# A two-stage adapter kernel: stage 1 over four PSUM banks instead of two, half rows split apart from the y sums, stores in four pieces, weight sums on GpSimd

## The chip, the cores and the metric

One core of a Trainium2 chip runs the whole program. The metric is the time of one execution on the device in microseconds (us). Five engines work beside each other: TensorE (PE, matmuls; PEld is its weight load), VectorE (DVE), ScalarE (ACT), GpSimd (POOL) and SyncE (SP), which here only issues DMAs. Each works through its instructions in order and waits on semaphores for the others.

## The reference

For each of 8 batches with 256 tokens and width 1024, in fp32:

```
x = x + x @ weight[itok_B_1_14[b]].T                    # stage 1: one 1024x1024 adapter, chosen per batch
base   = x @ W.T                                        # stage 2
logits = x @ Wr.T (+ 5 at the expert itok_B_0_7[b])     # 8 experts, the best 2, softmax over those 2
h      = x @ A.T                                        # 8 experts x 16
out    = x + base + 2 * sum_e gate_e * (h_e @ B_e.T)
```

## The kernel before

Every fp32 operand is split into a high part (fp32r, a cast on ACT) and a low part (raw minus high, a subtraction on DVE), and each product is made of three fp32r products: high x high, high x low, low x high.

**Stage 1** of a batch computes y = x + x @ weight.T in 8 rows `o` of 128 output channels. A row needs two half rows of weight, m = 2o and 2o+1 (128x512 each, 256 KB). SP loads them (`load_a`), ACT casts them (`high_a`, L389), DVE makes the low part (`low_a`, L544). Half rows of batches 1 to 7 stand in a ring of `RING` = 6; the load of a half row waits until PE is done with the one six before it (`half_done`). In batch 0 the half rows from 6 on have places of their own (`early_raw`, in the space of T1 to T3). PE adds a row up in one PSUM bank (L810 to L815). DVE then adds x to it (`sum_y`: L560 in batches 0 to 2, L562 and L564 after, where the high and low x are one 512-wide matmul), ACT casts y (`high_y`), DVE makes its low part (`low_y`). The rows alternate between two banks, `CD + o % 2`, and PE may begin row o when the sum of row o-2 has been read.

**Stage 2** of batches 0 and 1 (`stage2_plain`) multiplies y with the 1024x1160 matrix (W, A and Wr beside each other, with an identity added to its diagonal so that + x comes for free). From batch 2 on (`stage2`, `PLAIN` = 2) it uses a Strassen-Winograd form with 7 block products in place of 8. For this it needs sums of the four 512x580 blocks of the matrix, T1 to T4, once: `sum_t(k)` for k = 0 to 3 makes three sums of 128x580, `sum_t4(k)` one. GpSimd adds the identity (`add_identity`, L353). SP loads T1 to T3's blocks after the stage 1 of batch 0, T4's in the stage 1 of batch 2. ACT and DVE then split them: T1 and T3 in the rows of batch 1, T2 and T4 around batch 2. `gates` makes the softmax over two experts out of small operations on DVE, `turn` transposes the gated h on PE, `low_hgT` splits it, `lora` multiplies it with B.

The order in each engine is the order of the code. What matters around the change: DVE in batch 0 stands before its first `sum_y` until the language ids have landed (`bias`, L764 and L769). After batch 0, DVE runs `low_a21`, `low_b`, `sum_t(0)`, `sum_t(1)`, `gates(0,0)`, six `low_a` of batch 1, a `low_x`, `gates(0,1)`, `low_hgT`. SP issues the store of the batch before in two goes of 512 KB between the half rows 6, 7 and 8.

Of the kernel before, what the change touches and what calls it, by code (L numbers as in the profile page):

```python
# [69 lines left out]
def build(nc, xT, adapter_ids, lang_ids, w_adapt, w_res, b_lora, out):  # L70
    with ExitStack() as ctx:
# [160 lines left out]
        def _(sp):  # L232
# [49 lines left out]
            def store(b, t):  # L282
                wait_evac(sp, b, 4 * t + 3)
                rows = slice(t * P, (t + 1) * P)
                sp.dma_start(out[b, rows, TURN:D], out_sb[:, t, AR:AR + D - TURN]).then_inc(stored[t], 16)
                sp.dma_start(out[b, rows, 0:TURN], out_sb[:, t, ROW - TURN:ROW]).then_inc(stored[t], 16)
# [25 lines left out]
            for b in range(1, NB):  # L312
                load_a(b, a_id, RING)
                store(b - 1, 0)
                load_a(b, a_id, RING + 1)
                load_a(b, a_id, RING + 2)
                store(b - 1, 1)
                for m in range(RING + 3, 2 * OT):
                    load_a(b, a_id, m)
                    if b == PLAIN and m < RING + 3 + KC:  # L320
                        load_t4(m - RING - 3)
                if b + 1 < NB:
                    a_id = a_next
                    for m in range(RING):
                        load_a(b + 1, a_id, m)
                    load_x(b + 1)
                    if b + 2 < NB:
                        a_next = adapter(b + 2)
            for t in range(NT):
                store(NB - 1, t)  # L330
# [5 lines left out]
        def _(pool):  # L336
# [17 lines left out]

            for k in range(K):
# [8 lines left out]

            for k in range(KC):
                pool.wait_ge(t4_in[k], 16)
                add_identity(T4, k + KC, 0, t4_diag)


        @block.scalar  # L370
        def _(act):
# [159 lines left out]
            for m in range(ASIS + 1, RING):  # L531
                high_a(0, m)
# [9 lines left out]
        def _(dve):  # L542
# [41 lines left out]

            def sum_t(k):

                t1, t2, t3 = (w_raw[op][:, k, 1, :] for op in (T1, T2, T3))
                dve.wait_ge(t_in[k], 80)
                dve.wait_ge(t_diag, 2 * k + 1)
                nc.vector.tensor_tensor(t3, t3, t1, ALU.subtract).then_inc(t_sum, 1)  # L590
                dve.wait_ge(t_sum, 3 * k + 1)
                nc.vector.tensor_tensor(t1, t1, t2, ALU.subtract).then_inc(t_sum, 1)
                dve.wait_ge(t_sum, 3 * k + 2)
                nc.vector.tensor_tensor(t2, t3, t2, ALU.add).then_inc(t_sum, 1)

            def sum_t4(k):

                dve.wait_ge(t4_in[k], 16)
                dve.wait_ge(t4_diag, min(k + 1, 2))
                dve.wait_ge(t_sum, 3 * k + 3)  # L600
                t4 = w_raw[T4][:, k, 1, :]
                nc.vector.tensor_tensor(t4, t4, w_raw[T2][:, k, 1, :], ALU.subtract).then_inc(t4_sum, 1)
# [157 lines left out]
            for m in range(ASIS + 1, RING):  # L760
                low_a(0, m)
            dve.wait_ge(consts, 4)
            dve.wait_ge(lang_in, 16)
            nc.vector.tensor_tensor(bias[:].rearrange("p (b e) -> p b e", b=NB),  # L764
                                    out_sb[:, 1, 0:NB * NE].rearrange("p (b e) -> p b e", b=NB),
# [204 lines left out]
```

## Time and profile before

| what | value |
| --- | --- |
| median of 3 runs | 435.19 us (434.33 to 436.7) |
| the profiled execution's own time | 435.04 us |
| its span, first to last instruction | 433.3 us |
| PE busy / PEld busy | 415.9 us (96%) / 383.0 us (88%) |
| DVE / ACT / POOL busy | 282.1 us (65%) / 174.8 us (40%) / 16.5 us (4%) |
| granted TensorE clock | 0.998 of full |
| DMA | 60.85 MB, mean 140 GB/s |

Matmuls overlap in the profile, and a matmul that starts after a wait is shown longer, so PE's busy share hides short waits. How fast PE works is read from the distance between the starts of matmuls, and from the busy time of the weight loads (PEld), which has gaps where PE waits. A batch of the later ones takes about 50 us: some 24 us of stage 1 and 26 us of stage 2.

### The profile page before, as it was taken

The page shows a single profiled execution, that of the slowest core. Times are in us where ns is not written, and L with a number is a line of the kernel's source. Part 1 is how long each engine was busy: PE and PEld are TensorE (multiplying, and loading weights), DVE is VectorE, ACT ScalarE, POOL GpSimd, SP SyncE. Part 2 cuts the span into 40 slices and gives each one's busy share as a digit, 9 for nine tenths or more (in the row PEclk, how much of TensorE's full clock was granted, in tenths as well). Part 3 has the DMA queues.
Part 4 walks back from the last instruction along what each step waited for, and adds up shares of the span by engine and source line. Part 5 has one row for each costly group of instructions (what it writes and reads, how often), then busy time and mean ns, then how long its engine had stood idle before and what let it go on. Part 6 is the DMA issues. An engine that isn't in the chain of part 4 may idle for free.

```text
span 433.3 us, 7571 instructions
## 1 busy us (share of the span) xinstructions
PE 415.9 (96%) x2822; PEld 383.0 (88%) x2822; DVE 282.1 (65%) x712; ACT 174.8 (40%) x378; POOL 16.5 (4%) x26
## 2 busy tenths in 40 slices
PE   7999979899999889999999999999999999999996
PEld 4889979899999879978998799987999789987996
DVE  2779994671815798467865788556875678656833
ACT  3467253551643436133632346133551336324320
POOL 0031420000001000000000000000000000000000
PEclk9999999999999999999999999999999999999999
DMA  7997615542039411274305622085213742073002
GB/s 245 393 387 252 212 60 153 192 142 98 1 99 347 151 38 61 89 245 154 97 2 196 199 94 98 9 282 168 91 36 107 240 141 97 2 227 113 1 2 97
DMA packets 35172, 60.85 MB, mean 140 GB/s; under 512 B 4032, under 2 KB 10560, under 8 KB 35136
## 3 DMA queue, kind: packets, MB, share of 16 engines
q1 hardware_dynamic: 34560, 59.33, 41.5%
q10 hardware_dynamic: 576, 1.05, 0.8%
q8 instruction: 22, 0.36, 0.4%
q14 instruction: 14, 0.11, 0.1%
HBM read 51.97 MB, written 8.39 MB: 139 GB/s over the span
## 4 chain that ended last, share of the span: by engine, by line
PE 52%; DVE 23%; DMA 11%; ACT 6%; SPq 4%; issue 2%; POOL 1%; DVEq 0%; ACTq 0%
PE ps L877 29%; DMA a_raw<-w_adapt 9%; DVE a_hl L544 8%; PE ps L825 7%; PE ps L845 6%; PE ps L813 4%; ACT a_hl L389 3%; PE ps L815 3%; DVE w_hl L544 2%; DVE x_raw L564 2%; DVE y_hl L544 2%; DVE x_raw L562 2%; PE ps L810 2%; SPq L256 2%; DVE early_hl L544 1%
## 5 line engine op out<-in xcount | busy, mean ns | idle before, releaser
L815 PE MATMUL ps<-x_hl,a_hl 128*128 128x256 f32 x464 | 129.7, 280 | 0.0
L813 PE MATMUL ps<-x_hl,a_hl 128*128 128x512 f32 x320 | 118.1, 408 | 0.7
L544 DVE TENSOR_TENSOR a_hl<-a_raw,a_hl 128x512 fp32r<-128x512 f32 x116 | 76.6, 695 | 61.5 <-ACT a_hl L389 61.5
L815 PEld LDWEIGHTS ps<-x_hl,a_hl 128*128 128x128 f32 x464 | 87.7, 189 | 0.0
L877 PE MATMUL ps<-w_hl,s_hl 128*128 128x290 f32 x576 | 80.3, 298 | 1.9 <-DVE s_hl L544 1.2
L813 PEld LDWEIGHTS ps<-x_hl,a_hl 128*128 128x128 f32 x320 | 60.0, 187 | 24.4 <-DVE a_hl L544 6.6
L877 PEld LDWEIGHTS ps<-w_hl,s_hl 128*128 128x128 f32 x576 | 78.1, 189 | 2.3 <-DVE s_hl L544 1.5
L389 ACT CAST a_hl<-a_raw 128x512 fp32r<-128x512 f32 x116 | 67.2, 617 | 18.7 <-DMA a_raw<-w_adapt 18.5
L877 PE MATMUL ps<-w_hl,y_hl 128*128 128x290 f32 x432 | 60.9, 299 | 0.6 <-DVE y_hl L544 0.6
L877 PEld LDWEIGHTS ps<-w_hl,y_hl 128*128 128x128 f32 x432 | 58.6, 189 | 1.0 <-DVE y_hl L544 0.8
L810 PE MATMUL ps<-x_hl,a_hl 128*128 128x256 f32 x144 | 42.8, 297 | 3.8 <-DVE x_raw L560 2.4
L395 ACT CAST y_hl<-x_raw 128x128 fp32r<-128x128 f32 x32 | 9.5, 298 | 78.3 <-DVE x_raw L564 57.2
L825 PE MATMUL ps<-w_hl,y_hl 128*128 128x290 f32 x288 | 40.6, 298 | 0.4 <-DVE w_hl L544 0.4
L811 PE MATMUL ps<-x_hl,a_hl 128*128 128x256 f32 x144 | 40.7, 282 | 0.0
L825 PEld LDWEIGHTS ps<-w_hl,y_hl 128*128 128x128 f32 x288 | 39.3, 190 | 0.6 <-issue 0.6
L397 ACT CAST y_hl<-x_raw 128x256 fp32r<-128x256 f32 x32 | 13.0, 406 | 53.0 <-DVE x_raw L564 34.9
L434 ACT COPY out_sb<-ps 128x290 f32<-128x290 f32 x48 | 19.2, 402 | 37.4 <-PE ps L877 36.8
L810 PEld LDWEIGHTS ps<-x_hl,a_hl 128*128 128x128 f32 x144 | 27.4, 190 | 7.2 <-DVE x_raw L560 4.2
L544 DVE TENSOR_TENSOR x_hl<-x_raw,x_hl 128x512 fp32r<-128x512 f32 x32 | 21.6, 697 | 13.3 <-ACT x_hl L381 12.8
L845 PE MATMUL ps<-b_hl,hgT_hl 128*128 128x290 f32 (+1 forms) x192 | 26.5, 292 | 2.5 <-DVE hgT_hl L544 2.5
L544 DVE TENSOR_TENSOR y_hl<-x_raw,y_hl 128x128 fp32r<-128x128 f32 (+1 forms) x64 | 23.1, 361 | 7.6 <-ACT y_hl L397 7.6
L845 PEld LDWEIGHTS ps<-b_hl,hgT_hl 128*128 128x128 f32 x192 | 25.1, 189 | 3.0 <-DVE hgT_hl L544 2.7
(71 smaller groups left out, 404.5 us busy)
## 6 DMA issues: line engine op xcount, KB each, us to landing
a_raw<-w_adapt SPq DMA_DIRECT2D x117, 256.0 KB, 3.4
x_raw<-xT SPq DMA_DIRECT2D x28, 256.0 KB, 4.2
out<-out_sb SPq DMA_DIRECT2D x16, 384.0 KB, 3.5
w_raw<-w_res SPq DMA_DIRECT2D x16, 290.0 KB, 6.0
w_raw<-w_res SPq DMA_DIRECT2D x16, 162.0 KB, 5.0
early_raw<-w_adapt SPq DMA_DIRECT2D x10, 256.0 KB, 5.9
w_raw<-w_res SPq DMA_DIRECT2D x16, 128.0 KB, 5.1
out<-out_sb SPq DMA_DIRECT2D x16, 128.0 KB, 4.0
```

The lines of the kernel that those rows point to most:

```text
L389: nc.scalar.copy(half_row(b, m, a_hl, early_hl)[:, 0, :], half_row(b, m, a_raw, early_raw)[:, 1, :]).then_inc(a_high, 1)
L395: nc.scalar.copy(y_hl[:, A11, 0, o, :], x_raw[:, o, 0:P]).then_inc(y_high, 1)
L397: nc.scalar.copy(y_hl[:, A12:A22 + 1, 0, o - KC, :], x_raw[:, o, :].rearrange("p (t n) -> p t n", t=NT)).then_inc(y_high, 1)
L434: nc.scalar.copy(out_sb[:, t, col:col + Q], ps[:, bank + run, 0:Q]).then_inc(snap, 1)
L544: return nc.vector.tensor_tensor(to, raw, high.bitcast(F32), ALU.subtract)
L810: nc.tensor.matmul(bank[:, 0:TOK], a_h, x_hl[:, k, 0, :], start=(k == 0), stop=False)
L811: nc.tensor.matmul(bank[:, 0:TOK], a_h, x_hl[:, k, 1, :], start=False, stop=False)
L813: nc.tensor.matmul(bank, a_h, x_hl[:, k, :, :].rearrange("p h n -> p (h n)"), start=(k == 0), stop=False)
L815: last = nc.tensor.matmul(bank[:, 0:TOK], a_l, x_hl[:, k, 0, :], start=False, stop=(k == K - 1))
L825: last = nc.tensor.matmul(ps[:, bank + run, 0:Q], yy, w_hl[op][:, k % KC, h, run * Q:(run + 1) * Q], start=(start and i == 0), stop=(stop ...
L845: last = nc.tensor.matmul(ps[:, bank, cols], hgT_hl[:, t, g, :], b_hl[:, h, at], start=False, stop=(i == 2), skip_group_check=True)
L877: last = nc.tensor.matmul(ps[:, bank + run, 0:Q], y[:, yl, k, :], w_hl[op][:, k, h, run * Q:(run + 1) * Q], start=(start and k == 0 and i ...
```

## The change

Stage 1 uses four PSUM banks in turn, and PE waits for the sum of row o-4 in place of o-2. From batch 1 on, DVE makes the low parts of half rows 2o+4 and 2o+5 after the sum of row o (before: 2o+5 and 2o+6). In batch 0 two more half rows are split ahead, the others stand before the sums of y, the weight splits come one or two rows earlier, and the language bias stands after row 2. The store of a batch is issued as 384, 128, 384 and 128 KB after the half rows 6, 8, 10 and 12. All sums of T1 to T4 are made by GpSimd, the same three per k and the one of T4 that DVE made before. In the diff `pool` and `nc.gpsimd` mark GpSimd, `dve` and `low_` VectorE, `pe` TensorE.

```diff
+        def stage1_bank(o):
+            return (CD, CD + 1, CB, CB + 1)[o % 4]
...
-                load_a(b, a_id, RING)
-                store(b - 1, 0)
-                load_a(b, a_id, RING + 1)
-                load_a(b, a_id, RING + 2)
-                store(b - 1, 1)
-                for m in range(RING + 3, 2 * OT):
+                for m in range(RING, 2 * OT):
                     load_a(b, a_id, m)
-                    if b == PLAIN and m < RING + 3 + KC:
-                        load_t4(m - RING - 3)
+                    at = m - RING
+                    if at in (0, 2, 4, 6):
+                        store(b - 1, at // 4, at // 2 % 2)
+                    elif b == PLAIN and at // 2 < KC:
+                        load_t4(at // 2)
...
+            def sum_t(k):
+                t1, t2, t3 = (w_raw[op][:, k, 1, :] for op in (T1, T2, T3))
+                pool.wait_ge(t_diag, sum(T_DIAG[:k + 1]))
+                nc.gpsimd.tensor_tensor(t3, t3, t1, ALU.subtract).then_inc(t_sum, 1)
+                pool.wait_ge(t_sum, 3 * k + 1)
+                nc.gpsimd.tensor_tensor(t1, t1, t2, ALU.subtract).then_inc(t_sum, 1)
+                pool.wait_ge(t_sum, 3 * k + 2)
+                nc.gpsimd.tensor_tensor(t2, t3, t2, ALU.add).then_inc(t_sum, 1)
...
+                nc.gpsimd.tensor_tensor(t4, t4, w_raw[T2][:, k, 1, :], ALU.subtract).then_inc(t4_sum, 1)
...
+                if b == 0 and o == 0:
+                    dve.wait_ge(x_split, XP)
...
+                    if b == 0:
+                        for m in (2 * o + RING + 2, 2 * o + RING + 3):
+                            if m < 2 * OT:
+                                low_a(b, m)
                     sum_y(b, o)
-                    for m in (2 * o + 5, 2 * o + 6):
-                        if RING <= m < 2 * OT:
-                            low_a(b, m)
+                    if b > 0:
+                        for m in (2 * o + 4, 2 * o + 5):
+                            if RING <= m < 2 * OT:
+                                low_a(b, m)
                     low_y(b, o)
-                    if b == 0 and o >= 4:
-                        low_w(o - 4)
+                    if b == 0 and o == 2:
+                        language_bias()
+                    if b == 0 and o >= 2:
+                        low_w(o - 2)
...
-                    bank = ps[:, CD + o % 2, :]
-                    if o >= 2:
-                        pe.wait_ge(y_sum, b * OT + o - 1)
+                    bank = ps[:, stage1_bank(o), :]
+                    if o >= 4:
+                        pe.wait_ge(y_sum, b * OT + o - 3)
                     else:
-                        wait_bank(pe, b - 1, CD + o)
+                        wait_bank(pe, b - 1, stage1_bank(o))
```

DVE at the begin of the stage 1 of batches 3 to 7; L562 and L564 (in the changed kernel L598 and L600) are the sums of y, a_hl a half row's low part, y_hl the low part of y. Before:

```order
L562 TENSOR_TENSOR x_raw<-ps,x_raw 128x256
L564 TENSOR_TENSOR x_raw<-ps,x_raw 128x256
L544 TENSOR_TENSOR a_hl<-a_raw,a_hl 128x512
L544 TENSOR_TENSOR y_hl<-x_raw,y_hl 128x128
L562 TENSOR_TENSOR x_raw<-ps,x_raw 128x256
L564 TENSOR_TENSOR x_raw<-ps,x_raw 128x256
L544 TENSOR_TENSOR a_hl<-a_raw,a_hl 128x512 x2
L544 TENSOR_TENSOR y_hl<-x_raw,y_hl 128x128
```

And DVE at the same place in the changed kernel:

```order
L598 TENSOR_TENSOR x_raw<-ps,x_raw 128x256
L600 TENSOR_TENSOR x_raw<-ps,x_raw 128x256
L578 TENSOR_TENSOR y_hl<-x_raw,y_hl 128x128
L598 TENSOR_TENSOR x_raw<-ps,x_raw 128x256
L600 TENSOR_TENSOR x_raw<-ps,x_raw 128x256
L578 TENSOR_TENSOR a_hl<-a_raw,a_hl 128x512 x2
L578 TENSOR_TENSOR y_hl<-x_raw,y_hl 128x128
```

The half rows moved one place on DVE: after the sum of row 1 stand half rows 6 and 7, no longer 7 and 8. ACT's order in these batches is word for word the old one (y 0, half row 6, y 1, half rows 7 and 8, y 2, ...), so the first of the two half rows that DVE takes after a sum is one that ACT casts before that sum's y.

DVE between batch 0 and batch 1 before the change (w_raw_52, 53 and 54 are T1, T2 and T3):

```order
L544 TENSOR_TENSOR b_hl<-b_raw,b_hl 128x1024
L590 TENSOR_TENSOR w_raw_54<-w_raw_54,w_raw_52 128x580
L592 TENSOR_TENSOR w_raw_52<-w_raw_52,w_raw_53 128x580
L594 TENSOR_TENSOR w_raw_53<-w_raw_54,w_raw_53 128x580
L590 TENSOR_TENSOR w_raw_54<-w_raw_54,w_raw_52 128x580
L592 TENSOR_TENSOR w_raw_52<-w_raw_52,w_raw_53 128x580
L594 TENSOR_TENSOR w_raw_53<-w_raw_54,w_raw_53 128x580
L644 TENSOR_TENSOR logits<-ps,bias 128x8
```

GpSimd in the changed kernel, from the identity of the first T block on:

```order
L357 TENSOR_TENSOR w_raw_52<-w_raw_52,ident 128x128
L367 TENSOR_TENSOR w_raw_54<-w_raw_54,w_raw_52 128x580
L369 TENSOR_TENSOR w_raw_52<-w_raw_52,w_raw_53 128x580
L371 TENSOR_TENSOR w_raw_53<-w_raw_54,w_raw_53 128x580
L357 TENSOR_TENSOR w_raw_52<-w_raw_52,ident 128x128
L357 TENSOR_TENSOR w_raw_54<-w_raw_54,ident 128x68
```

All twelve sums left DVE (six stood before `gates(0,0)`, three before and three after the second `low_hgT` of batch 0), and stand on GpSimd between its identity adds; the four of T4 went the same way.

## Rows read from the trace of the kernel before

**Rows 1.** Windows by stage: span, then busy time of each engine, clock, DMA share, GB/s.
```profile
7.62:34.32 26.70, 24.66 (x185) 23.39 (x186) 17.94 (x34) 13.92 (x28) 4.95 (x9) 1.00 1.05 386
34.32:67.08 32.76, 29.90 (x221) 29.32 (x220) 30.50 (x69) 16.69 (x35) 9.39 (x7) 1.00 0.48 151
67.08:93.65 26.57, 25.06 (x195) 23.48 (x193) 15.09 (x30) 11.80 (x25) 0.00 (x0) 1.00 0.58 182
93.65:122.98 29.33, 29.33 (x221) 29.19 (x219) 13.59 (x44) 12.68 (x29) 0.00 (x0) 1.00 0.15 51
122.98:149.03 26.05, 24.79 (x195) 23.48 (x193) 13.35 (x26) 9.68 (x21) 1.18 (x2) 1.00 0.68 232
149.03:178.18 29.15, 26.72 (x197) 26.01 (x196) 24.56 (x67) 13.17 (x30) 0.00 (x0) 1.00 0.15 52
202.60:228.48 25.88, 25.88 (x197) 25.88 (x195) 19.64 (x58) 12.02 (x27) 0.00 (x0) 1.00 0.18 59
```

**Rows 2.** Windows of the five stages 1 of batches 3 to 7: first, and sum.
```profile
178.18:202.60 24.42, 24.26 (x131) 19.42 (x129) 14.48 (x33) 7.92 (x17) 0.00 (x0) 1.00 0.63 198
...
sum 121.67, PE 120.98 PEld 97.09 DVE 72.33 ACT 39.45 POOL 0.00; mean PE 24.20 PEld 19.42 DVE 14.46 ACT 7.89 POOL 0.00
```

**Rows 3.** PE timeline, first matmuls of rows 0 and 1, batches 4 and 1: start, duration.
```profile
228.48 0.39 PE L813 MATMUL ps<-x_hl,a_hl 128*128 128x512 f32 x1
...
231.25 0.39 PE L813 MATMUL ps<-x_hl,a_hl 128*128 128x512 f32 x1
...
67.07 0.28 PE L810 MATMUL ps<-x_hl,a_hl 128*128 128x256 f32 x1
...
69.94 0.28 PE L810 MATMUL ps<-x_hl,a_hl 128*128 128x256 f32 x1
```

**Rows 4.** Timeline of DVE and ACT, a row of batch 4's stage 1; in brackets idle, releaser.
```profile
238.59 0.42 DVE L562 TENSOR_TENSOR x_raw<-ps,x_raw 128x256 f32<-128x256 f32 x1
239.04 0.42 DVE L564 TENSOR_TENSOR x_raw<-ps,x_raw 128x256 f32<-128x256 f32 x1
240.35 1.29 DVE L544 TENSOR_TENSOR a_hl<-a_raw,a_hl 128x512 fp32r<-128x512 f32 x2 [0.89 <-ACT a_hl L389]
241.56 0.29 DVE L544 TENSOR_TENSOR y_hl<-x_raw,y_hl 128x128 fp32r<-128x128 f32 x1
241.76 0.42 DVE L562 TENSOR_TENSOR x_raw<-ps,x_raw 128x256 f32<-128x256 f32 x1
...
239.70 1.14 ACT L389 CAST a_hl<-a_raw 128x512 fp32r<-128x512 f32 x2
```

**Rows 5.** Chain that ended last: loads of half row 7, batches 1 and 3.
```profile
70.33 6.44 DMA a_raw<-w_adapt
...
181.39 5.12 DMA a_raw<-w_adapt
```

**Rows 6.** PE timeline, waits of PE in batch 0.
```profile
15.45 0.39 PE L810 MATMUL ps<-x_hl,a_hl 128*128 128x256 f32 x1 [0.91 <-DVE x_raw L560]
...
31.09 0.38 PE L810 MATMUL ps<-x_hl,early_hl 128*128 128x256 f32 x1 [1.05 <-DVE x_raw L560]
...
61.16 0.56 PE L845 MATMUL ps<-b_hl,hgT_hl 128*128 128x154 f32 x3 [2.49 <-DVE hgT_hl L544]
```

**Rows 7.** DVE timeline after batch 0: first weight sum, and begin of the gates.
```profile
47.10 0.93 DVE L590 TENSOR_TENSOR w_raw<-w_raw,w_raw 128x580 f32<-128x580 f32 x1 [0.42 <-POOL w_raw L353]
...
51.82 0.16 DVE L644 TENSOR_TENSOR logits<-ps,bias 128x8 f32<-128x8 f32 x1
```

**Rows 8.** Timelines of GpSimd and DVE in batch 2; the chain at 41 us.
```profile
135.27 0.46 POOL L353 TENSOR_TENSOR w_raw<-w_raw,ident 128x128 f32<-128x128 f32 x1 [76.04 <-DMA w_raw<-w_res]
...
135.32 0.96 DVE L544 TENSOR_TENSOR a_hl<-a_raw,a_hl 128x512 fp32r<-128x512 f32 x1 [0.89 <-ACT a_hl L389]
136.52 0.69 DVE L544 TENSOR_TENSOR a_hl<-a_raw,a_hl 128x512 fp32r<-128x512 f32 x1 [0.24 <-ACT a_hl L389]
...
41.62 5.38 POOL w_raw L353
```

More of the change, by code:

```diff
@@ L280, in load_b, with store @@
                 sp.dma_start(b_raw[:, 1, D - TURN:D], b_lora[:, 0:TURN]).then_inc(b_in, 16)
-            def store(b, t):
-                wait_evac(sp, b, 4 * t + 3)
+            def store(b, t, part):
                 rows = slice(t * P, (t + 1) * P)
-                sp.dma_start(out[b, rows, TURN:D], out_sb[:, t, AR:AR + D - TURN]).then_inc(stored[t], 16)
-                sp.dma_start(out[b, rows, 0:TURN], out_sb[:, t, ROW - TURN:ROW]).then_inc(stored[t], 16)
+                if part == 0:
+                    wait_evac(sp, b, 4 * t + 3)
+                    sp.dma_start(out[b, rows, TURN:D], out_sb[:, t, AR:AR + D - TURN]).then_inc(stored[t], 16)
+                else:
+                    sp.dma_start(out[b, rows, 0:TURN], out_sb[:, t, ROW - TURN:ROW]).then_inc(stored[t], 16)
             a_id = adapter(0)
@@ L329, in _ @@
             for t in range(NT):
-                store(NB - 1, t)
+                store(NB - 1, t, 0)
+                store(NB - 1, t, 1)
             for t in range(NT):
@@ L353, in add_identity, with sum_t4 @@
                         nc.gpsimd.tensor_tensor(to, to, ident[:, first:first + n], ALU.add).then_inc(done, 1)
+            T_DIAG = [sum(s == 1 for j in (k, k + KC) for s, *_ in diagonal(j)) + sum(s == 0 for s, *_ in diagonal(k))
+                      for k in range(KC)]
+            T4_DIAG = [sum(s == 0 for s, *_ in diagonal(k + KC)) for k in range(KC)]
+            def sum_t(k):
[6 more added lines that the diff above has]
+                nc.gpsimd.tensor_tensor(t2, t3, t2, ALU.add).then_inc(t_sum, 1)
+            def sum_t4(k):
+                pool.wait_ge(t4_diag, sum(T4_DIAG[:k + 1]))
+                pool.wait_ge(t_sum, 3 * k + 3)
+                t4 = w_raw[T4][:, k, 1, :]
+                nc.gpsimd.tensor_tensor(t4, t4, w_raw[T2][:, k, 1, :], ALU.subtract).then_inc(t4_sum, 1)
             for k in range(K):
@@ L467, in stage2_plain @@
                 if b == 0:
-                    for k in range(5, K):
+                    for k in range(OT - 2, K):
                         high_w(k)
@@ L530, in _ @@
             high_x(0, 3)
-            for m in range(ASIS + 1, RING):
+            for m in range(ASIS + 1, RING + 2):
                 high_a(0, m)
@@ L583, in low_b @@
                 low(b_hl[:, 1, :], b_raw[:, 1, :], b_hl[:, 0, :]).then_inc(b_split, 1)
[L585 to L602, printed above, removed]
             def low_t(op, k):
@@ L759, in _ @@
             low_x(0, 3)
[L760 removed]
+            for m in range(ASIS + 1, RING + 2):
                 low_a(0, m)
[L762 to L765, printed above, removed]
[L766 to L770 removed]
             for b in range(NB):
```

59 lines of the change are left out of this document (31 added, 28 removed).

## The prediction

> **What bounds the kernel now.** I read the windows by stage first, with PE and PEld in mind. In the stage 2 of batch 3 PEld is busy for the whole window: 25.88 us of 25.88 [rows 1]. That is PE at its pace. In the stages 1 of batches 3 to 7 it is busy for 97.09 us of 121.67 [rows 2], so part of the gap may be PE waiting. How much, the timeline tells: in batch 4 row 0 starts at 228.48 and row 1 at 231.25, so an unstalled row takes 2.77 us, and eight take 22.2 us [rows 3]. The five stages 1 could take 111 us and take 121.67: 10.7 us of waits. In batch 1, where three matmuls stand in place of two, a row takes 2.87 us (67.07 to 69.94), eight 23.0 us [rows 3]; the windows of batches 1 and 2 are 26.57 and 26.05 us [rows 1], 3.6 and 3.1 us of waits. Stage 2 of batch 0 takes 32.76 us against 29.33 in batch 1 with the same 221 matmuls, and that of batch 2 takes 29.15 against 25.88 with the same 197 [rows 1]: 3.4 and 3.3 us. So PE bounds the kernel, with about 27 us of waits, the two of batch 0's stage 1 counted below. The change aims at them.
>
> What are the waits? In a row of batch 4, DVE's period from the start of one sum to the next is 241.76 - 238.59 = 3.17 us, longer than PE's 2.77 [rows 4]. It is a loop between two engines: the sum must end before ACT casts y and then the half rows, from 239.70; DVE waits 0.89 us for that, and then has two low parts to make in a row, 1.2 us to the start of y's.
>
> **Batches 3 to 7, stage 1.** ACT's order is unchanged, DVE's moves by one half row. After the sum the first of the two low parts is of a half row that ACT has cast before, so it fills the 0.89 us: it takes 0.60, the distance of two (1.21 us from 240.35 to 241.56, halved [rows 4]). The second starts where the pair started. The period is 3.17 - 0.60 = 2.57 us, under PE's 2.77. In rows 4 and 5 y is 256 wide and the loop longer by some 0.2 us, level with PE, and after row 5 there are no half rows left. What is late next is a load: half row 7 of batch 3 took 5.12 us [rows 5], with a whole 512 KB store ahead of it and one more behind. Now 384 KB stand ahead, and the next 384 KB come after half row 10. On SP the four pieces and the loads are the same number of DMAs; each store piece waits for an eviction that is long done, so nothing queues behind it. The four banks cover a late sum: PE needs row o-4. The banks CB and CB+1 must be evicted before rows 2 and 3, over 5 us (two rows) after the batch starts. I leave 0.25 us of waits in each batch: 5 x 22.4 = 112.2, so -9.4 us. Ends: -10.7 if nothing waits, -4.5 if loads keep half of it.
>
> **Batch 1, stage 1.** Half row 7's load took 6.44 us [rows 5] between two stores, and the same loop sets the other rows, with a T split more on each engine, and a sum of one operation in place of two. -3.2, 0.4 us left; ends 0 (GpSimd's last sums hold up DVE here) and -3.6.
>
> **Batch 2.** T4's loads and the four T4 sums lie in its stage 1. The sums leave DVE (4 x 0.79, a sixth of the stretch from 47.10 to 51.82 [rows 7]) and come back as pauses of its low parts, see below. Half rows 8 to 14 stand behind the T4 loads and will hardly be early. I take -1.8 for stage 1 (ends +0.5 and -3.1). Stage 2's wait of 3.3 us came from a DVE that ended stage 1 late, two sums and a T2 split behind; -2.7, ends -1.0 and -3.3.
>
> **Batch 0, stage 1.** PE waited 0.91 us at 15.45 for the first sum, which stood behind the language ids' landing, and 1.05 us at 31.09 for another [rows 6]. With four banks neither wait is left: PE takes the row two further before it asks. The half rows are split ahead of the sums, so DVE's lag moves to y and w, which stage 2 needs one k at a time. -2.0 for these two, -0.4 for their refill (0.39 us in place of 0.28 for the matmul after a wait) and shorter ones beside them: -2.4. Stage 1 ends at 34.32 - 2.4 = 31.9.
>
> **From batch 0 to batch 1: the part with a price.** Before, DVE made six sums between 47.10 and 51.82 [rows 7], the gates came after, and PE then waited 2.49 us at 61.16 for low_hgT [rows 6]. From the gates' start to that wait's end are 61.16 - 51.82 = 9.3 us of DVE work. Without the sums the gates start when PE's first 96 of 218 matmuls of this stage are done, 31.9 + 0.44 x 29.33 = 44.8, and end at 54.1. PE asks for the result at 61.16 - 2.49 - 2.4 = 56.3. So there are 2.2 us to spare, and all 3.4 us of the stage's waits would go.
>
> But the sums now run on GpSimd beside these DVE instructions, and the two hinder each other. At 135.27 GpSimd's 128x128 add took 0.46 us; the DVE low part issued at 135.32 took 0.96 us, while the next took 0.69 [rows 8]: 0.27 us lost to an add of 0.46. The other way round, an add issued at 41.62, when DVE ran one low part after another, took 5.38 us [rows 8].
>
> The Trainium skill, SBUF — State Buffer, Who interferes with whom, says that a VectorE instruction with two SBUF inputs and a GpSimd instruction that reads SBUF take turns on a shared port pair, and that the second to issue "fully blocks" until the first has finished. Both rows agree, and the rule speaks against this change: each 128x580 sum would stop DVE for most of its length; the price of that is rival C's.
>
> No row shows a 128x580 operation of GpSimd. By width, one takes at most 0.46 x 580/128 = 2.08 us, and at least DVE's 0.79 for the same. What it takes from DVE is 0 where DVE is idle, and by width 0.27 x 580/128 = 1.22 us where it meets a low part. T(0)'s blocks landed at 41.62 and would land at about 39.2, T(1)'s a few us later; T(2) and T(3) are issued after low_a21 as before. So up to PE's question at 56.3 mainly six of the twelve sums can meet DVE: 6 x 1.22 = 7.3 us, less the 2.2 to spare: PE waits 5.1 us in place of 3.4. I take this middle: +1.7 on stage 2, and -2.4 + 1.7 = -0.7 up to the start of batch 1, at 66.4. Ends: no meeting, -2.4 - 3.4 = -5.8; all twelve meet, 14.6 - 2.2 - 5.8 = +6.6.
>
> The Trainium skill, GPSIMD Engine Reference, Elementwise — side-by-side cycle accounting, gives 4497 ns for a two-input add of 2048 fp32 elements; by that an estimate for 580 is 1.27 us, twelve are 15 us, and all would be done by about 56. No run here shows it.
>
> **The sum.** -9.4 - 3.2 - 1.8 - 2.7 - 0.7 = -17.8. The profiled execution took 435.04 us (a span of 433.3 and 1.7 around it, which stay), the median of three runs 435.19, so one can stand for the other: 435.04 - 17.8 = 417.2, I say 417.
>
> **Rivals.** B, the sums cost nothing: they run where DVE stands idle, as the 135.27 add nearly does. Then -5.8 before batch 1, and near full gains after: -9.4 - 3.4 - 2.6 - 3.1 - 5.8 = -24.3, 411 us. Against it: DVE is busy for 30.50 of 32.76 us in that stage [rows 1], though 9 of these leave.
>
> C, every sum blocks DVE for its whole 1.22 us and all are in the way: +6.6 before batch 1, -1.5 in batch 1, +0.5 and -1.0 in batch 2, -9.4 after: -4.8, 430 us. For it: the low part at 135.32. Against: T(2) and T(3) land late, when PE no longer asks.
>
> D, slower: GpSimd starves. The add at 41.62 waited 4.9 us for a gap. If each of the twelve sums waits so (4.9 + 1.6), they end at 39.2 + 12 x 6.5 = 117. ACT's casts of T3 stand in batch 1's rows ahead of the half rows', so row 4 could not start before, and its stage 1 would end near 128 and not at 93.65: +35, less 13.9 from batches 2 to 7, 456 us. It decides from 4.7 us per sum on (an end at 96, where the loss of 13.9 equals the gain). Against: DVE's long runs of low parts are in batch 0 alone, and it waits for PE for several us before and between the gates.
>
> E, the loads bind: half rows land no earlier with spread stores, the loop on DVE is shorter for nothing in half of the rows: -4.5, -1.5, 0, -2.7, -2.0 = -10.7, 424 us. For it: the 5 and 6 us of rows 5. Against: only row 3 of a batch waited on a load; the other waits were DVE's own.
>
> **How the numbers follow.** Forecast 0.50, B 0.25, E 0.10, C 0.10, D 0.05. The range 410 to 429 leaves out D, most of C and the better end of B. A change of 0.5% (2.2 us) is about what a measurement tells from none. Faster by more than that are the forecast, B, E and most of C: 0.93; within it some of C: 0.03; slower D: 0.04.
>
> **What would show it.** Right: stage 1 of batches 3 to 7 near 22.4 us each, DVE waiting for PE at its sums; GpSimd with sums of 1.3 to 2.1 us, or longer where DVE runs beside it, and DVE low parts of over 1.5 us next to them between 40 and 65 us; batch 1 starting near 66. Wrong: batch 1 at 61 (B) or beyond 72 (C, D), ACT waiting for t_sum in batch 1 (D), half rows cast late in rows 3 to 6 of all batches (E).

## The result, and the profile after

The changed kernel takes 421.18 us (median of 4 runs, 419.89 to 421.46), the kernel before 435.94 in the same comparison (434.33 to 437.78): ratio 0.965, 95% interval 0.961 to 0.970, faster by 3.5%. The profiled execution took 421.34 us, its span is 419.6. So 13.7 us of span are gone where 17.8 were forecast. The ratios leave out executions in the chip's slower state: in the run with two banks below, two of four, its profiled one among them. The windows by stage, of the kernel after (batch 0's stages 1 and 2, batch 1's, batch 2's), answer to [rows 1]; columns as there.

```profile
7.57:31.23 23.66, 23.66 (x185) 23.25 (x186) 17.96 (x34) 14.27 (x27) 3.75 (x8) 1.00 1.04 380
31.23:68.45 37.22, 31.71 (x221) 30.88 (x220) 32.11 (x58) 17.08 (x36) 24.11 (x20) 0.95 0.48 166
68.45:93.02 24.57, 23.50 (x195) 23.12 (x194) 14.89 (x30) 12.14 (x26) 1.43 (x1) 1.00 0.63 194
93.02:122.35 29.33, 29.33 (x221) 29.19 (x219) 13.36 (x44) 12.24 (x28) 0.00 (x0) 1.00 0.16 54
122.35:147.37 25.02, 24.00 (x195) 23.28 (x194) 16.64 (x27) 10.54 (x23) 8.21 (x6) 1.00 0.72 239
147.37:173.77 26.40, 26.13 (x197) 25.90 (x196) 22.31 (x62) 12.30 (x29) 0.00 (x0) 1.00 0.19 60
```

And the five stages 1 of batches 3 to 7, as in [rows 2]: the first, the one that is longer than the rest, and the sum.

```profile
173.77:195.95 22.18, 22.18 (x130) 19.39 (x129) 14.89 (x34) 8.23 (x17) 0.00 (x0) 1.00 0.71 214
...
317.93:341.54 23.61, 22.76 (x131) 19.41 (x130) 14.78 (x34) 8.20 (x17) 0.00 (x0) 1.00 0.66 202
...
sum 112.36, PE 111.51 PEld 97.03 DVE 74.39 ACT 40.77 POOL 0.00; mean PE 22.30 PEld 19.41 DVE 14.88 ACT 8.15 POOL 0.00
```

| place | before | after | difference | forecast |
|---|---|---|---|---|
| batch 0, stage 1 | 26.70 | 23.66 | -3.0 | -2.4 |
| batch 0, stage 2 | 32.76 | 37.22 | +4.5 | +1.7 |
| batch 1, stage 1 | 26.57 | 24.57 | -2.0 | -3.2 |
| batch 2, stage 1 | 26.05 | 25.02 | -1.0 | -1.8 |
| batch 2, stage 2 | 29.15 | 26.40 | -2.75 | -2.7 |
| batches 3 to 7, stage 1 | 121.67 | 112.36 | -9.3 | -9.4 |

Four of the six places are within 1 us of the forecast. Batch 1's stage 1 misses by 1.2, and one place goes the other way: batch 0's stage 2 loses 4.5 us, which takes back more than its stage 1 gained. There PE is busy for 31.71 of 37.22 us, GpSimd (POOL) for 24.11, and the granted clock is 0.95.

The row of batch 4 that answers to [rows 4], in the timeline of DVE and ACT after the change (start, duration; in brackets idle and releaser):

```profile
231.06 0.42 DVE L598 TENSOR_TENSOR x_raw<-ps,x_raw 128x256 f32<-128x256 f32 x1
231.51 0.42 DVE L600 TENSOR_TENSOR x_raw<-ps,x_raw 128x256 f32<-128x256 f32 x1
231.86 0.68 DVE L578 TENSOR_TENSOR a_hl<-a_raw,a_hl 128x512 fp32r<-128x512 f32 x1
232.83 0.69 DVE L578 TENSOR_TENSOR a_hl<-a_raw,a_hl 128x512 fp32r<-128x512 f32 x1 [0.29 <-ACT a_hl L415]
233.44 0.28 DVE L578 TENSOR_TENSOR y_hl<-x_raw,y_hl 128x128 fp32r<-128x128 f32 x1
233.64 0.42 DVE L598 TENSOR_TENSOR x_raw<-ps,x_raw 128x256 f32<-128x256 f32 x1
...
232.18 1.14 ACT L415 CAST a_hl<-a_raw 128x512 fp32r<-128x512 f32 x2
```

The first low part now follows the sum at once, and of the 0.89 us wait 0.29 is left. From sum to sum it is 233.64 - 231.06 = 2.58 us (forecast 2.57), and PE's 2.77 sets the pace.

Now the place that lost. These are DVE, GpSimd and PE in batch 0's stage 2 (L578 are low parts, L367 to L371 the sums, L840 the matmuls of stage 2).

```profile
38.97 8.33 DVE L578 TENSOR_TENSOR w_hl<-w_raw,w_hl 128x580 fp32r<-128x580 f32 x6 [0.15 <-ACT w_hl L431]
...
40.13 1.84 POOL L367 TENSOR_TENSOR w_raw<-w_raw,w_raw 128x580 f32<-128x580 f32 x1
42.04 1.81 POOL L369 TENSOR_TENSOR w_raw<-w_raw,w_raw 128x580 f32<-128x580 f32 x1
43.93 1.82 POOL L371 TENSOR_TENSOR w_raw<-w_raw,w_raw 128x580 f32<-128x580 f32 x1
...
40.82 1.86 PE L840 MATMUL ps<-w_hl,y_hl 128*128 128x290 f32 x12 [1.23 <-DVE w_hl L578]
44.62 4.58 PE L840 MATMUL ps<-w_hl,y_hl 128*128 128x290 f32 x21 [1.95 <-DVE w_hl L578]
```

Six low parts of the last weights take 8.33 us, 1.39 each, and the three of them that stand among the sums 1.94 to 1.98; the shortest of their kind in this stage takes 0.75. From 40.1 to 46.4 us sums and low parts take turns one by one, and the sums take 1.8 us each. Each k of PE's first product needs two of these low parts, and PE waits 1.23 and 1.95 us for them. What follows, in windows of 40 to 48 us (span, then PE, PEld, DVE, ACT and POOL busy, granted clock):

```profile
40.00:44.00 4.00, 1.86 (x12) 1.65 (x12) 4.00 (x3) 3.29 (x6) 3.77 (x4) 1.00 0.04 15
44.00:46.00 2.00, 1.38 (x6) 1.41 (x7) 2.00 (x2) 0.00 (x0) 2.00 (x2) 0.65 0.00 0
46.00:48.00 2.00, 2.00 (x10) 2.00 (x10) 2.00 (x4) 0.00 (x0) 1.92 (x3) 0.50 0.00 0
```

PE was busy for 1.86 of the 4 us from 40 to 44, and then its clock is granted at 0.65 and at 0.50, which is the lower of its two levels (1.2 GHz). From 44.62 to 48 us, 3.4 us, it waits for nothing and issues 16 matmuls; from 48 on 32 take 4 us, so 16 would take 2.0, and 1.4 us are lost. In the kernel before DVE ran ten of these low parts without a pause, and PE waited for them for 0.37 us:

```profile
38.13 6.81 DVE L544 TENSOR_TENSOR w_hl<-w_raw,w_hl 128x580 fp32r<-128x580 f32 x10
...
39.70 8.31 PE L825 MATMUL ps<-w_hl,y_hl 128*128 128x290 f32 x60 [0.37 <-DVE w_hl L544]
```

A third loss comes at the gates of the second half (DVE's are the steps of `gates(0, 1)` on 1 or 8 columns, L860 is PE's use of their result):

```profile
58.84 0.16 DVE L673 RECIPROCAL p<-half 128x1 f32<-128x1 f32 x1
59.04 1.25 DVE L675 TENSOR_TENSOR p<-p,e 128x1 f32<-128x1 f32 x1
60.35 1.43 DVE L680 SCALAR_TENSOR_TENSOR g<-iota,top_at,p 128x8 f32<-128x8 f32 x1
...
58.84 1.44 POOL L367 TENSOR_TENSOR w_raw<-w_raw,w_raw 128x580 f32<-128x580 f32 x1
60.35 1.40 POOL L369 TENSOR_TENSOR w_raw<-w_raw,w_raw 128x580 f32<-128x580 f32 x1
...
62.55 0.74 PE L860 MATMUL ps<-b_hl,hgT_hl 128*128 128x154 f32 x4 [2.33 <-DVE hgT_hl L578]
```

Two tiny steps end when a sum ends, 1.25 us and 1.43 us after their start, and PE waits 2.33 us for the result, as before the change (2.49 [rows 6]).

### The profile page after: what moved, and what is told of

Read it like the earlier page. It is cut to its first block, busy times and chain, and to the rows that moved or that the text cites. A ratio compares the mean times of both kernels' runs of the same rounds, so it can differ in the third digit from the quotient of the medians.

```text
span 419.6 us, 7563 instructions
## 1 busy us (share of the span) xinstructions
PE 405.4 (97%) x2822; PEld 383.8 (91%) x2822; DVE 284.9 (68%) x696; ACT 176.6 (42%) x378; POOL 38.5 (9%) x42
## 4 chain that ended last, share of the span: by engine, by line
PE 71%; DVE 15%; DMA 6%; SPq 3%; ACT 2%; issue 2%; ACTq 0%
PE ps L891 30%; PE ps L828 17%; PE ps L830 10%; PE ps L840 7%; PE ps L860 6%; DVE w_hl L578 5%; DMA a_raw<-w_adapt 4%; DVE a_hl L578 3%; DMA early_raw<-w_adapt 1%; PE ps L825 1%; PE ps L826 1%; SPq L259 1%; DVE x_raw L596 1%; ACT w_hl L431 1%; DVE y_hl L578 1%
## 5 line engine op out<-in xcount | busy, mean ns | idle before, releaser
L828 PE MATMUL ps<-x_hl,a_hl 128*128 128x512 f32 x320 | 111.5, 394 | 0.8 <-DVE a_hl L578 0.8
L578 DVE TENSOR_TENSOR a_hl<-a_raw,a_hl 128x512 fp32r<-128x512 f32 x116 | 80.0, 711 | 29.4 <-ACT a_hl L415 29.4
L415 ACT CAST a_hl<-a_raw 128x512 fp32r<-128x512 f32 x116 | 68.2, 618 | 22.7 <-DMA a_raw<-w_adapt 22.2
L891 PE MATMUL ps<-w_hl,y_hl 128*128 128x290 f32 x432 | 60.6, 298 | 0.0
L891 PEld LDWEIGHTS ps<-w_hl,y_hl 128*128 128x128 f32 x432 | 58.6, 189 | 0.2
L840 PE MATMUL ps<-w_hl,y_hl 128*128 128x290 f32 x288 | 42.4, 306 | 3.2 <-DVE w_hl L578 3.2
L840 PEld LDWEIGHTS ps<-w_hl,y_hl 128*128 128x128 f32 x288 | 40.9, 196 | 3.7 <-issue 3.6
L460 ACT COPY out_sb<-ps 128x290 f32<-128x290 f32 x48 | 19.3, 401 | 40.1 <-PE ps L891 40.1
L578 DVE TENSOR_TENSOR y_hl<-x_raw,y_hl 128x128 fp32r<-128x128 f32 (+1 forms) x64 | 24.2, 378 | 12.5 <-ACT y_hl L423 8.5
L578 DVE TENSOR_TENSOR x_hl<-x_raw,x_hl 128x512 fp32r<-128x512 f32 x32 | 22.5, 727 | 13.3 <-ACT x_hl L407 12.9
L598 DVE TENSOR_TENSOR x_raw<-ps,x_raw 128x256 f32<-128x256 f32 x40 | 16.8, 421 | 18.3 <-PE ps L830 18.2
L578 DVE TENSOR_TENSOR w_hl<-w_raw,w_hl 128x580 fp32r<-128x580 f32 x32 | 27.9, 902 | 1.5 <-ACT w_hl L431 0.9
```

The lines of the kernel that those rows point to most:

```text
L415: nc.scalar.copy(half_row(b, m, a_hl, early_hl)[:, 0, :], half_row(b, m, a_raw, early_raw)[:, 1, :]).then_inc(a_high, 1)
L460: nc.scalar.copy(out_sb[:, t, col:col + Q], ps[:, bank + run, 0:Q]).then_inc(snap, 1)
L578: return nc.vector.tensor_tensor(to, raw, high.bitcast(F32), ALU.subtract)
L598: nc.vector.tensor_tensor(y, ps[:, stage1_bank(o), 0:TOK], y, ALU.add).then_inc(y_part, 1)
L828: nc.tensor.matmul(bank, a_h, x_hl[:, k, :, :].rearrange("p h n -> p (h n)"), start=(k == 0), stop=False)
L840: last = nc.tensor.matmul(ps[:, bank + run, 0:Q], yy, w_hl[op][:, k % KC, h, run * Q:(run + 1) * Q], start=(start and i == 0), stop=(stop ...
```

## The experiments

The stage times in this part are taken between PE's first matmuls of the stages.

**All sums back on VectorE.** The sixteen sums are issued by `nc.vector` at their old places, and the T2 splits of batch 2 go back to theirs; the rest of the change stays.

```diff
-                nc.gpsimd.tensor_tensor(t3, t3, t1, ALU.subtract).then_inc(t_sum, 1)
...
+                nc.vector.tensor_tensor(t3, t3, t1, ALU.subtract).then_inc(t_sum, 1)
```

> The changed kernel with all sixteen weight sums back on VectorE, at the places they had before the change. Theory (the sums on GpSimd stop VectorE's weight splits, and PE waits for these): PE's waits on the weight splits at 39 and 42 us, with the slow matmuls behind them, are gone (about 5 us), the wait for low_hgT stays near 2.5 us since six sums stand before the gates again; batch 1 starts near 63 in place of 68.4, the whole takes about 416 us. Rival (the splits are late because batch 0's new order on VectorE puts them behind the sums of y; GpSimd has no part in it): batch 1 still starts at 66 or later, 420 us or more.

Measured 416.74 us, ratio 0.957 [0.955, 0.960]: 4.4 us below the changed kernel. Batch 0's stage 2 takes 34.61 and batch 1 starts at 65.86. The time is the theory's, and so is PE's wait for low_hgT (2.74 us), but batch 1 starts 2.9 us later than it said. A part of that is the clock, which falls behind the wait; the theory did not have this.

```profile
56.00:62.00 6.00, 3.42 (x20) 3.42 (x21) 5.62 (x21) 3.50 (x9) 0.86 (x2) 0.85 0.00 0
62.00:66.00 4.00, 4.00 (x27) 3.98 (x26) 2.67 (x5) 1.31 (x4) 0.00 (x0) 0.80 0.00 0
```

The four sums of T4 make no difference that shows: with them on VectorE batch 2's stage 1 takes 23.08 us and its stage 2 28.59, with them on GpSimd 25.02 and 26.40, 51.67 against 51.42 together.

**Two PSUM banks.**

```diff
-            return (CD, CD + 1, CB, CB + 1)[o % 4]
+            return CD + o % 2
```

with PE's wait for the sum of row o-2, and its wait for bank CB+1 in stage 2, again.

> The changed kernel with two PSUM banks in stage 1 and the wait for the sum of row o-2. Theory (what made batches 3 to 7 faster is the order of the half rows on VectorE, whose period fell under PE's 2.77 us; the banks only matter in batch 0): stage 1 of batches 3 to 7 stays at 22.2 to 22.6 us each, batch 0's stage 1 grows by 1 to 4 us, the whole takes 422 to 426 us. Rival (the four banks are the gain): stages 1 of batches 3 to 7 go back to about 24 us, the whole takes 430 us or more.

Ratio 0.973 [0.964, 0.982], from executions of 420.04 and 426.32 us: too wide to tell the whole from the changed kernel's 0.961 to 0.970. The stages are those of one execution of 427.42 us. In it PE has two long waits, both in batch 0:

```profile
16.62 0.39 PE L825 MATMUL ps<-x_hl,a_hl 128*128 128x256 f32 x1 [2.03 <-DVE x_raw L596]
...
66.94 3.18 PE L860 MATMUL ps<-b_hl,hgT_hl 128*128 128x154 f32 x12 [7.77 <-DVE hgT_hl L578]
```

Behind the first the clock is granted at 0.75, 0.50 and 0.89 (16 to 22 us), and batch 0's stage 1 takes 27.42 us in place of 23.66. Its stage 2 takes 39.47: PE is late enough not to wait for a weight split, but the sums of T(2) now run beside the six half rows of batch 1, which take 7.62 us. From batch 1 on the clock is 1.00, and the stages 1 of batches 3 to 7 stay at 22.2 to 23.2. So in this execution two banks cost a wait in batch 0's stage 1, as the theory has it, and little where the half rows come in time; what the four banks are worth in the median is not shown.

**The old order of half rows on VectorE.**

```diff
-                        for m in (2 * o + 4, 2 * o + 5):
+                        for m in (2 * o + 5, 2 * o + 6):
```

> The changed kernel with VectorE's order of half rows from batch 1 on as before (2o+5 and 2o+6 after the sum of row o), four banks kept. Theory: VectorE's period is 3.17 us again, PE waits for low parts in rows 4 to 7, the stages 1 of batches 3 to 7 take 23.5 to 24.4 us each, the whole takes 427 to 432 us. Rival (the banks are the gain): stages 1 stay near 22.2, 421 us.

Measured 434.21 us, ratio 0.999 [0.996, 1.002]: without this one line the change gains nothing that can be told from no change. That is more than was expected, since batches 1 and 2 lose too (stages 1 of 27.36 and 27.58 us). Of the 9.3 us of batches 3 to 7 the old order takes back 5.6 (117.99 us in all, 23.5 to 23.8 each, as the theory said); the other 3.7 stay. DVE's row of batch 4 is the old one again, 245.08 - 241.90 = 3.18 us apart with the wait of 0.89:

```profile
241.90 1.29 DVE L578 TENSOR_TENSOR a_hl<-a_raw,a_hl 128x512 fp32r<-128x512 f32 x2 [0.89 <-ACT a_hl L415]
...
245.08 1.29 DVE L578 TENSOR_TENSOR a_hl<-a_raw,a_hl 128x512 fp32r<-128x512 f32 x2 [0.89 <-ACT a_hl L415]
```

**Stores in two goes of 512 KB,** behind half rows 6 and 8, as before the change.

> The changed kernel with the stores of a batch in two goes of 512 KB after half rows 6 and 8, as before. Theory (the stores delay half rows 7 and 8 by the time of 128 and 384 KB, which shows only where the load is the last to come): 0 to 0.5 us in each of the batches 1 to 7, the whole takes 421 to 425 us. Rival (the spread is what lets the rows run at PE's pace): half of each batch's gain is lost, 426 us or more.

Measured 423.94 us, ratio 0.974 [0.970, 0.977], 2.8 above the changed kernel: row 3 takes 3.97, 3.75 and 3.57 us in batches 3, 5 and 7, in place of 2.77. The whole is where the theory has it, its split is not: stage 1 loses 1.1 to 1.5 us in batches 2, 3, 5 and 7, where it allowed 0.5, and nothing in batches 1, 4 and 6.

**The half-row order alone,** put into the kernel before (from batch 1 on). On ScalarE the half rows and y keep their order; only the T splits of batches 1 and 2 stand one half row earlier or later there.

```diff
-                    for m in (2 * o + 5, 2 * o + 6):
+                    for m in (2 * o + 4, 2 * o + 5) if b > 0 else (2 * o + 5, 2 * o + 6):
```

> The kernel before, with one part of the change alone: from batch 1 on the pairs of half rows are cast and split as (2 o + 4, 2 o + 5), with the row sum y between the two on ScalarE, in place of (2 o + 5, 2 o + 6) behind it; two banks, stores in two goes, sums on VectorE and batch 0 stay. Theory (this order is what the 9.3 us of batches 3 to 7 come from, and the stores in two goes cost some 3 us of it): stage 1 of batches 3 to 7 falls from 121.7 to 112.5 to 116 us in all, batch 1's and 2's by 0 to 2.5 each, the whole is 424 to 430 us. Rival (the order pays only with four banks or spread stores): stage 1 of batches 3 to 7 stays above 118.5, the whole is 431 to 436 us.

Measured 423.34 us, ratio 0.971 [0.968, 0.974]: this part alone is worth 12.2 us, all the rest together about 2 more, and the two intervals overlap (changed kernel 0.961 to 0.970). The windows of batch 0, and the sum of the five stages 1:

```profile
7.84:34.21 26.37, 24.38 (x185) 23.36 (x185) 17.96 (x34) 13.92 (x28) 5.25 (x9) 1.00 1.06 391
34.21:68.19 33.98, 31.41 (x221) 30.85 (x219) 30.71 (x69) 16.68 (x35) 5.16 (x7) 0.95 0.46 147
```
```profile
sum 113.40, PE 113.28 PEld 97.45 DVE 74.39 ACT 40.32 POOL 0.00; mean PE 22.66 PEld 19.49 DVE 14.88 ACT 8.06 POOL 0.00
```

Here batch 1 starts at 68.19, in the changed kernel at 68.45: what the change does for batch 0 brings batch 1 no earlier. Batch 0 is not edited here, and yet its stage 2 takes 33.98 us in place of 32.76: PE waits 2.19 us for low_hgT, and the clock falls behind that wait, as it did not in the profile of the kernel before. With two stores of 512 KB the five stages 1 take 1 us more than in the changed kernel, not three. The 2.8 us of the run with two goes don't return here, so the price of the larger stores depends on what else is ahead; why stays open.

**Sums on GpSimd, but only once b is split,** so that none can meet a weight split:

```diff
+                pool.wait_ge(b_split, 1)
                 sum_t(k)
```

> The changed kernel, with GpSimd's twelve sums made to wait until VectorE has split b (about 47.5 us), so that none of them meets a weight split. Theory (of the 4.5 us by which batch 0's stage 2 grew, some 3.5 us are the meetings with the weight splits and 1 to 1.5 us the clock that fell behind them): TensorE's waits at the weight splits and the granted clock of 0.5 to 0.65 at 44 to 48 us go; the gates and the wait for low_hgT stay as they are or grow by up to 1.5 us, since more sums now run beside them; batch 1 starts at 64.5 to 67 in place of 68.45 and the whole is 417 to 420 us. Rival (the sums cost the same wherever they run in this stage, as it was forecast, with the gates as the place): what is saved at the splits is lost at the gates and at the T1 to T3 splits of batch 1, batch 1 starts at 68 to 69, the whole is 421 to 423 us.

Measured 423.33 us, ratio 0.974 [0.970, 0.978]. The rival is right, and the cost larger than it said. The waits at the splits shrink from 3.2 us in all to 1.0 and the clock stays at 1.00 to 56 us, but twelve sums in a row, from 44.7 us on (b is split earlier than the 47.5 expected), then stand beside the six half rows of batch 1 and the gates. DVE's half rows, PE's wait and the windows behind it:

```profile
49.88 7.94 DVE L579 TENSOR_TENSOR a_hl<-a_raw,a_hl 128x512 fp32r<-128x512 f32 x6
...
63.39 2.94 PE L861 MATMUL ps<-b_hl,hgT_hl 128*128 128x154 f32 x11 [7.38 <-DVE hgT_hl L579]
```
```profile
56.00:60.00 4.00, 0.01 (x1) 0.00 (x0) 3.92 (x9) 0.05 (x1) 3.78 (x4) 0.83 0.00 0
60.00:64.00 4.00, 0.61 (x3) 0.61 (x4) 3.78 (x13) 1.95 (x5) 3.78 (x5) 0.50 0.00 0
64.00:68.00 4.00, 4.00 (x18) 4.00 (x18) 3.60 (x2) 1.49 (x4) 3.84 (x3) 0.50 0.00 0
```

The six half rows take 7.94 us; in the changed kernel, where GpSimd was waiting for T(2) at that time, they took 3.69. PE waits 7.38 us, and after that its clock is at 0.50 for some 4 us more, in which it issues 18 matmuls in place of 32. Batch 0's stage 2 takes 40.69 us.

**The twelve sums late on VectorE,** behind all it does for batch 0; T4's stay on GpSimd:

```diff
-                sum_t(k)
...
                 low_hgT(b, 1)
+                if b == 0:
+                    for k in range(KC):
+                        sum_t(k)
```

> The changed kernel, with the twelve sums of T1 to T3 back on VectorE, but behind everything that VectorE does for batch 0 (after the last low part of hgT); the four of T4 stay on GpSimd. Theory (GpSimd's sums hold up VectorE's weight splits and gates in batch 0's stage 2, and with that TensorE and its clock): no wait of TensorE for weight splits, granted clock 1.00 throughout batch 0, low_hgT(0, 0) no longer late, so stage 2 of batch 0 falls from 37.2 to 33 to 34.5 us, batch 1 starts at 64 to 66 in place of 68.45, and the whole is 416 to 418 us, 3 to 5 below the changed kernel; twelve times 0.7 us of sums lie in the 5 us in which VectorE has nothing to do before the first row of batch 1 and a little beyond it. Rival (the sums cost whichever engine runs them; the border of the batches has no room): batch 1 starts at 65 but its first rows lose 3 to 4 us again, the whole is 420 to 422 us.

Measured 414.68 us, ratio 0.955 [0.951, 0.959]: 6.5 below the changed kernel, more than the theory's 3 to 5. Batch 0's stage 2 takes 30.30 us at a clock of 1.00, and batch 1 starts at 61.74:

```profile
31.44:61.74 30.30, 29.67 (x221) 29.33 (x219) 24.03 (x60) 17.29 (x36) 5.08 (x8) 1.00 0.58 201
61.74:86.70 24.96, 23.25 (x195) 23.08 (x194) 21.97 (x40) 12.05 (x26) 0.00 (x0) 1.00 0.59 190
```

The sums are not free there. The last of them runs past the end of row 0, and the first sum of y stands behind it, at 69.03, 4.4 us after that row's end (64.61); PE loses 1.87 us before row 3. This run changes the engine and the place of the sums at once; on GpSimd at this late place they were not run.

```profile
59.96 0.75 DVE L615 TENSOR_TENSOR w_raw<-w_raw,w_raw 128x580 f32<-128x580 f32 x1
...
69.03 0.42 DVE L585 TENSOR_TENSOR x_raw<-ps,x_raw 128x256 f32<-128x256 f32 x1
```

**Batch 0's stores one place later in batch 1.**

```diff
-                    if at in (0, 2, 4, 6):
+                    if b == 1:
+                        if at in (2, 4, 6, 8):
+                            store(0, (at - 2) // 4, (at - 2) // 2 % 2)
+                    elif at in (0, 2, 4, 6):
```

> The changed kernel, with batch 0's four store pieces each one place later in batch 1 (behind half rows 8, 10, 12 and 14 in place of 6, 8, 10 and 12). Theory (the load of half row 7, issued right behind the first store piece, is late because of that piece: landed 6.5 us after its issue): row 3 of batch 1 takes 3.0 to 3.6 us in place of 4.37, stage 1 of batch 1 23.4 to 23.9 in place of 24.6, the whole 420 to 421 us. Rival (something else on the DMA engines at that moment makes it late, such as the fetch of instructions at 74.6 us that took 2.11 us): row 3 keeps 4.2 to 4.5 us and the load of half row 7 its 6 us or more, the whole is 421 to 422 us.

Measured 418.57 us, ratio 0.961 [0.956, 0.966]. Row 3 of batch 1 takes 2.88 us, stage 1 23.03, 1.5 less than in the changed kernel: moving the store away removes the wait. That the store alone makes the load late is not shown: in the run with sums behind b, with the store at its old place, half row 7 took 4.15 us (issued at 74.90, landed at 79.05) and row 3 did not wait. Against the changed kernel the intervals overlap; batch 0's stage 2 (36.33 in place of 37.22) and batch 2's stage 1 (26.27 in place of 25.02), which this edit does not touch, differ by as much from one profiled execution to the other.

**Both, with better places:** the sums of k = 0 before the last low_hgT, those of k = 3 behind batch 1's second row, six between; and the late stores.

```diff
+                        if o == 1:
+                            sum_t(3)
...
+                if b == 0:
+                    sum_t(0)
                 low_hgT(b, 1)
+                if b == 0:
+                    sum_t(1)
+                    sum_t(2)
```

> The run with the twelve sums late on VectorE, with two edits more: the sums of k = 0 stand before the last low part of hgT (where VectorE waited 2.98 us for ScalarE), those of k = 3 behind batch 1's second row, so that only six stand between; and batch 0's stores one place later in batch 1, as in the run with late stores. Theory (what is left of the sums' cost there is that the twelve run 4.4 us past the end of batch 1's first row and make its row 3 wait 1.87 us): that row's loss goes, batch 1's stage 1 takes 23.0 to 23.6 us in place of 24.96, batch 1 starts at 61.5 to 62.5 as there, and the whole is 411.5 to 413.5 us, below both kernels. Rival (the row waits because half rows 6 and 7 land late, and VectorE is merely late at the same time, or the sums of k = 0 now hold up low_hgT and the end of batch 0): 414 to 416 us.

Measured 414.04 us, ratio 0.950 [0.948, 0.953]: the fastest here, though not apart from the run with the twelve sums late (0.951 to 0.959). The time is the rival's, but neither of its two reasons shows. Batch 0's stage 2 takes 29.37 us, which is the 29.33 of batch 1: no wait of PE is left in it. Batch 1's row 3 still takes 3.55 us, its stage 1 23.76; half row 7 landed at 68.82, well before the row's turn at 71.41, so what is left there is not the load. It is the three sums moved behind row 1: the sum of row 2, which PE ended at 71.41, stands behind them, the low part of half row 8 behind that, and PE waits for it before row 4.

```profile
71.52 0.75 DVE L618 TENSOR_TENSOR w_raw<-w_raw,w_raw 128x580 f32<-128x580 f32 x1
...
73.79 0.42 DVE L588 TENSOR_TENSOR x_raw<-ps,x_raw 128x256 f32<-128x256 f32 x1
74.12 0.68 DVE L570 TENSOR_TENSOR a_hl<-a_raw,a_hl 128x512 fp32r<-128x512 f32 x1
...
74.95 0.36 PE L835 MATMUL ps<-x_hl,a_hl 128*128 128x256 f32 x1 [0.51 <-DVE a_hl L570]
```

In the profiled execution the first row of batch 0 took 5.06 us in place of 3.37: the clock is granted at 0.59 and 0.56 from 8 to 12 us, behind a wait of 1.86 us for the first load. Batch 2's stage 1 took 26.04. Both eat what the edits gained.

## Why the prediction was right, and where it was off

417 us were predicted and 421.2 measured, inside the range of 410 to 429, on the right side. By the time alone rival E's 424 is nearer, but its mechanism is not what shows: it had batches 3 to 7 gain 4.5 us, and they gained 9.3. Two small slips of the sum change nothing: the waits that it lists add up to 26 us, not 27, and 5 x 22.4 is 112.0.

*Batches 3 to 7: right, by its own mechanism.* The loop between DVE and ACT was the limit; the low part that no longer waits for ACT shortens it to 2.58 us and PE's pace takes over. -9.3 against -9.4. With the old order alone 5.6 of these 9.3 us are gone; the new order alone, in the kernel before, gives 8.3 of them (113.40). So the order carries most of it, and part of it can also be had without, by what else the change does. Of the 0.25 us of waits left to each batch, four batches have none and batch 6 has 1.4, where ACT waits 2.16 us for a load to land: the loads are what is late next, as forecast.

*Batch 0's stage 1: right, a little low.* Both waits are gone. In the execution with two banks a single one came back, of 2.03 us at 16.62.

*Batch 2: right in sum* (-3.8 against -4.5). The four sums only move between its stages, as the first experiment shows.

*Batch 1's stage 1: -2.0 in place of -3.2.* Half row 7's load was to come sooner with 384 KB ahead of it in place of 512. The chain shows that it did not, against 6.44 us in [rows 5]:

```profile
71.64 6.47 DMA a_raw<-w_adapt
```

One load that stays late is the missing 1.2 us; with the stores later it goes. The size of the store ahead alone does not explain it: with 512 KB ahead again (stores in two goes) this load took 5.71 us and row 3 3.65 in place of 4.37.

*From batch 0 to batch 1: the step that was mis-sized*, +1.7 for stage 2 and in truth +4.5. The price of one meeting was right: a low part beside a sum takes 1.94 to 1.98 us in place of 0.76, so 1.2 against the 1.22 worked out by width. Three things in the step were not:

- The place. The prediction asked what the sums do to the gates, where DVE had 2.2 us to spare, and let the first product run at PE's pace up to 44.8. But T(0) landed there, and the sums met the weight splits, for which PE waits directly and nothing was to spare, as the 0.37 us of the kernel before show: 1.23 and 1.95 us of PE.
- The count. The sums of T(2) and T(3) were left out because PE would no longer ask. As PE was late by then, those of T(2) met the second gates, and the wait of 2.49 us stayed as 2.33, where it was to vanish.
- What a wait costs afterwards. None of the terms held a fall of the clock. It was granted at 0.50 behind the waits of 40 to 44 us, 1.4 us more. This term is not the sums' alone: the clock also fell in the runs with all sums on VectorE and with the half-row order alone, and of 13 executions of the kernel before 7 have a mean clock of 0.995 to 0.996, the others 0.998 to 1.000. The profile of the kernel before is one without a fall; with one, as in the run with the half-row order alone, its stage 2 of batch 0 would stand at about 34.0 and the loss at 3.2 us.

By these rows 1.23 + 1.95 + 1.4 + 2.33 = 6.9 of the 37.22 - 29.33 = 7.9 us are found by which the stage stands above batch 1's, where the prediction had 5.1; 1.0 us is not placed. The sums behind b show that the gates, once they were the place, cost even more than it feared (7.38 us), so its choice of the middle rested on the wrong stretch and not on a wrong price. And the sums late on VectorE agree that the cause is who runs beside what: the same twelve operations, at a time when VectorE waits for others and with none of them on GpSimd, let batch 1 start at 61.74, near the 61 of rival B. How much of that is the engine and how much the place can be read in part: at their old places on VectorE the stage took 34.61 us, late on VectorE 30.30.

On the shared port, the rule of the Trainium skill (SBUF — State Buffer, Who interferes with whom), that a VectorE instruction with two SBUF inputs and a GpSimd instruction that reads SBUF contend for a port pair that one of them holds alone, agrees with the rows of 40 to 46 and 58 to 62 us. It also says that a VectorE instruction with at most one SBUF input, outside its two-port modes, does not contend; the reciprocal at 58.84, which took 0.16 us beside a sum, agrees.

The length of a sum on GpSimd alone was bounded by 0.79 and 2.08 us; it is 1.40 to 1.44. The estimate of 1.27 us from the Trainium skill (GPSIMD Engine Reference, Elementwise — side-by-side cycle accounting) is 0.15 us low.

## What to carry to other kernels

In a loop between two engines look for the instruction that waits although its input could be ready, and give it one that was made a round earlier: one line of order was worth 12 us of 15 here. Work moved to GpSimd does not free VectorE where VectorE's instructions beside it have two inputs in SBUF, as the low parts here: count what it will run beside, ask of each such instruction whether the critical engine waits for it directly, and look for a stretch in which VectorE idles before taking another engine. A wait of TensorE can cost more than its length, since the clock after it may be granted at half.

## What the runs showed of the hardware

- From 40.1 to 46.4 us of the changed kernel, where GpSimd and VectorE both had work without a pause, they took turns one by one. In the kernel before, an add issued at 41.62 beside the same low parts took 5.38 us [rows 8]; nothing like it was seen in the changed kernel. When they take turns and when GpSimd starves stays open.
- A VectorE step on one column can wait 1.25 us for a GpSimd sum of 580.
- In the eleven traces TensorE's clock fell, up to the end of batch 7, only in batch 0 and only behind waits of PE, and the length of the wait does not tell whether it does. Among others it fell to 0.65 and 0.50 behind waits of 1.23 and 1.95 us (changed kernel), to 0.57 behind 0.48 and 1.95 (late stores), to 0.56 behind 2.74 (sums on VectorE), to 0.50 behind 2.19 (half-row order alone) and around a wait of 7.38 (sums behind b). It stayed at 1.00 behind 2.49 us in the kernel before [rows 1, 6] and behind 2.33 in the changed one, and with the old half rows behind 0.89, 1.95 and 0.99 us from 40 to 47.
- A load of 256 KB behind the same store took 6.47 us in one run and 4.15 in another. In the five traces where it took 6.2 us or more, a 16 KB packet of the instruction queue took 1.9 to 2.1 us about 3 us after the load's issue; where it took 4.2 to 5.3, that packet took 1.0 to 1.7, and in one trace 5.7 us stand with 2.2. Whether that packet is the cause or is held up by the same thing stays open.
